# Attention: the probabilities' low half on VectorE, their high half earlier on ScalarE, GpSimd's order changed

### What does this kernel compute?

```python
xn = _layernorm(x)
q = (xn @ Wq.T); k = (xn @ Wk.T); v = (xn @ Wv.T)        # 16, 4 and 4 heads of 128
q = _rms_norm(q, qn_w); k = _rms_norm(k, kn_w)
q = q * cos + _rotate_half(q) * sin
k = k * cos + _rotate_half(k) * sin
q = q * Dh ** (-0.5)
scores = jnp.einsum('bhgtd,bhkd->bhgtk', qg, k)
mask = (dist >= 0) & (dist <= WINDOW)
att = jax.nn.softmax(jnp.where(mask, scores, finfo.min))
ctx = jnp.einsum('bhgtk,bhkd->bhgtd', att, v)
s = ctx @ Wo.T
x = x + s * silu(ffn(xn))
```

### Which lines change?

ScalarE's copy that makes the probabilities' high half moves in each step from behind the query squares to the place before the query copy. The subtraction that makes their low half moves from GpSimd to VectorE, behind the query's low half. GpSimd first normalises the probabilities, then sums and scales the queries, and then the keys.

```diff
# ScalarE
                         s.wait_ge(ctx_done, u.n + 1)
                         nc.scalar.activation(cT[:, HI], ctx_view, ACT.Copy).then_inc(c_hi, 1)
+                    u = unit(j, l, SPLIT, part)
+                    if u:
+
+                        s.wait_ge(normed, u.n + 1)
+                        if not (isinstance(u.n, int) and u.n < 2):
+                            s.wait_ge(p_turn[u.par], turned(u) - 16)
+                        nc.scalar.activation(prow[:, u.par, HI], pr[:, u.par], ACT.Copy).then_inc(p_hi, 1)
                     u = unit(j, l, TURN, part)
...
                         r.then_inc(q_sq, 1)
-                    u = unit(j, l, SPLIT, part)
-                    if u:
-
-                        s.wait_ge(normed, u.n + 1)
-                        if not (isinstance(u.n, int) and u.n < 2):
-                            s.wait_ge(p_turn[u.par], turned(u) - 16)
-                        nc.scalar.activation(prow[:, u.par, HI], pr[:, u.par], ACT.Copy).then_inc(p_hi, 1)
                     t = own(j, l, KEYS, part)
# VectorE
                         nc.vector.tensor_tensor(qT[:, LO], turn_view, qT[:, HI], ALU.subtract).then_inc(q_lo, 1)
+                    u = unit(j, l, SPLIT, part)
+                    if u:
+
+                        v.wait_ge(p_hi, u.n + 1)
+                        nc.vector.tensor_tensor(prow[:, u.par, LO], pr[:, u.par], prow[:, u.par, HI], ALU.subtract).then_inc(p_lo, 1)
                     t = own(j, l, KEYS, part)
# GpSimd
-                def add(first, second, chain):
+                def normalise(first, second, sums, chain, scaled, n, done):
 
                     nc.gpsimd.tensor_tensor(first, first, second, ALU.add).then_inc(chain, 1)
-
-                def scale(first, sums, chain, scaled, n, done):
-
                     p.wait_ge(scaled, n + 1)
                     p.wait_ge(chain, n + 1)
                     nc.gpsimd.tensor_tensor(first.rearrange("p (h d) -> p h d", d=DH), first.rearrange("p (h d) -> p h d", d=DH),
                                             sums.unsqueeze(2).broadcast_to([P, G, DH]), ALU.mult).then_inc(done, 1)
 
                 def steps(j, l, part):
-                    u = unit(j, l, SPLIT, part)
-                    if u:
-
-                        p.wait_ge(p_hi, u.n + 1)
-                        nc.gpsimd.tensor_tensor(prow[:, u.par, LO], pr[:, u.par], prow[:, u.par, HI], ALU.subtract).then_inc(p_lo, 1)
-                    u = unit(j, l, PROJ, part)
-                    if u:
-
-                        p.wait_ge(q_rot, u.n + 1)
-                        add(m1[:, u.g], m2[:, u.par], q_chain)
                     u = unit(j, l, SCORE, part)
...
                     u = unit(j, l, PROJ, part)
                     if u:
-                        scale(m1[:, u.g], ss[:, u.g], q_chain, q_scale, u.n, q_ready)
+
+                        p.wait_ge(q_rot, u.n + 1)
+                        normalise(m1[:, u.g], m2[:, u.par], ss[:, u.g], q_chain, q_scale, u.n, q_ready)
                     t = own(j, l, 0, part)
                     if t:
 
                         p.wait_ge(k_rot, t.tile + 1)
-                        add(km1[:, :], km2[:, :], k_chain)
-                        scale(km1[:, :], kss[:, :], k_chain, k_scale, t.tile, k_ready)
+                        normalise(km1[:, :], km2[:, :], kss[:, :], k_chain, k_scale, t.tile, k_ready)
```

### What does the profiler show before the change?

The page is one execution under the profiler, slowest core; times in us unless marked ns, Lnnn a source line. Parts: engine busy times, 40 slices in busy tenths (PEclk is TensorE's granted clock), DMA queues, the critical chain, the costliest instruction groups (busy, mean ns, idle before and its releaser), DMA issues. The chain is left out here.

```text
span 626.3 us, 13190 instructions
## 1 busy us (share of the span) xinstructions
PE 566.2 (90%) x4160; PEld 374.8 (60%) x4160; DVE 424.2 (68%) x856; ACT 461.7 (74%) x1733; POOL 369.3 (59%) x361
## 2 busy tenths in 40 slices
PE   8979999788899899899899899899898699898985
PEld 3454665556676676676676676676676546464544
DVE  7837745466666666676676776776766567979595
ACT  3737544798898898898888888888888446665644
POOL 3311100578898898898898898898898410011132
PEclk9999999999999999999999999999999899999989
DMA  9996632013244233233233233233233230020203
GB/s 294 219 188 88 68 38 30 9 36 76 52 60 76 50 59 76 50 59 75 50 62 72 50 66 68 50 70 65 50 65 70 51 109 2 2 35 0 35 2 67
DMA packets 96206, 41.39 MB, mean 66 GB/s; under 512 B 83888, under 2 KB 91056, under 8 KB 96048
## 3 DMA queue, kind: packets, MB, share of 16 engines
q1 hardware_dynamic: 91664, 31.05, 23.4%
q0 software_dynamic: 4512, 9.96, 11.2%
HBM read 22.91 MB, written 3.67 MB: 42 GB/s over the span
## 5 line engine op out<-in xcount | busy, mean ns | idle before, releaser
L687 PE MATMUL outb<-wo,cT 128*128 128x256 f16 x768 | 95.5, 275 | 11.0 <-DVE cT L909 10.9
L1026 POOL TENSOR_TENSOR m<-m,l1xn 128x512 f32<-128x512 f32 x64 | 81.4, 1272 | 33.0 <-DVE l1xn L898 33.0
L687 PEld LDWEIGHTS outb<-wo,cT 128*128 128x128 f16 x768 | 74.0, 98 | 33.7 <-DVE cT L909 18.9
L672 PE MATMUL proj<-wq,xnT 128*128 128x512 f16 x384 | 93.4, 379 | 0.7 <-PEq L286 0.6
L817 ACT ACTIVATE sq<-proj 128x128 bf16<-128x128 f32 x256 | 67.4, 278 | 32.9 <-PE proj L672 31.9
L1040 POOL TENSOR_TENSOR hdnT<-pr,hdnT 128x512 f16<-128x512 f32 x64 | 74.2, 1160 | 18.5 <-ACT hdnT L825 17.7
L1050 POOL TENSOR_TENSOR pr<-pr,rden 128x512 f32<-128x512 f32 x64 | 66.8, 1043 | 2.0 <-DVE rden L939 2.0
L1032 POOL TENSOR_TENSOR m<-m,ss 128x512 f32<-128x512 f32 x64 | 66.8, 1043 | 0.4
L894 DVE TENSOR_TENSOR m<-proj,rope 128x512 f32<-128x512 f32 x64 | 43.8, 685 | 24.3 <-ACT sq L817 24.3
L672 PEld LDWEIGHTS proj<-wq,xnT 128*128 (+1 forms) x384 | 37.4, 98 | 32.5 <-issue 0.8
L909 DVE TENSOR_TENSOR cT<-ctxb,cT 128x512 f16<-128x512 f32 x64 | 43.7, 683 | 14.4 <-ACT cT L805 14.4
(11 more groups left out here) (180 smaller groups left out, 1286.7 us busy)
## 6 DMA issues: line engine op xcount, KB each, us to landing
vwin<-vown SPq DMA_DIRECT2D x32, 128.0 KB, 2.6
x_sb<-in_x SPq DMA_DIRECT2D x4, 512.0 KB, 7.4
wq<-in_wq POOLq DMA_DIRECT2D x4, 512.0 KB, 9.5
wo<-in_wo POOLq DMA_DIRECT2D x4, 512.0 KB, 11.1
wf<-in_wf POOLq DMA_DIRECT2D x4, 512.0 KB, 9.8
kT<-kT SPq DMA_DIRECT2D x14, 128.0 KB, 2.8
x<-x_sb SPq DMA_DIRECT2D x3, 512.0 KB, 5.3
x<-y POOLq DMA_DIRECT2D x6, 256.0 KB, 4.7
```

Of the source, the lines that this page charges most:

```text
L672: mm = e.matmul(bk[:, :], k.xnT[:, xs, kd, tokens(u)], w[:, ws, kd, cols], start=(kd == 0 and i == 0), stop=(kd == KD - 1 and i == 2))
L687: mm = e.matmul(out_b[u.b][:, 0:D], cT[:, cs, h].rearrange("p w q -> p (w q)"), k.wo[:, ws, u.g * G + h, :], start=(u.g == 0 and h == 0 an ...
L1026: nc.gpsimd.tensor_tensor(first, first, second, ALU.add).then_inc(chain, 1)
```

### What were the times without the change?

| what | before |
|---|---|
| time, median of 3 (lowest, highest) | 625.45 us (623.42, 628.88) |
| the profiled execution: its time, its span | 628.12 us, 626.3 us |
| busy share: TensorE, ScalarE, VectorE, GpSimd | 90%, 74%, 68%, 59% |
| GpSimd: probabilities' low half (L1040), x64 | 74.2 us, mean 1160 ns |
| GpSimd: rotation's sum (L1026), x64 | 81.4 us, mean 1272 ns |
| GpSimd: normalisation (L1050), x64 | 66.8 us, mean 1043 ns |
| ScalarE: probabilities' high half (L825), x64 | 41.2 us, mean 644 ns |
| ScalarE: query high half (L810), x64 | 38.1 us, mean 595 ns |
| VectorE: query low half (L920), x64 | 43.5 us, mean 680 ns |

### What was predicted before the run?

TensorE was taken to set attention's pace, losing time in two waits a tile. About 0.4 us from the keys and 0.35 from the context made 0.75 us a tile, 12 us over sixteen, giving 613 us, range 604 to 624.

### Faster or slower?

The kernel now needs 1.4% more time.

The changed kernel takes 634.85 us (median of four, 633.10 to 635.11), against 625.77 us for the kernel before beside it. The ratio is 1.0136, with a 95% interval of 1.0088 to 1.0184: slower by 1.4%. The profiled execution has a span of 632.9 us, where that of before has 626.3.

A forecast was written before the change was run, and what follows sets the result against it.

The forecast's parts named there:

- two waits of each tile: TensorE in attention: waits for the keys' and context's low halves, 1.36 us a tile, 22 us over sixteen, the most returnable.
- the keys' wait: TensorE's wait for the keys' low half, 11.8 us before: keys come about 0.4 us earlier, squares at most 0.25 late.
- the price of what was added: VectorE's queue: the moved subtraction takes some 0.7 us per unit, 2.7 us a tile, and VectorE still has room.
- GpSimd would shed 1.16 us: GpSimd's queue: it loses 1.16 us of subtraction and normalises first, 1.3 us earlier than behind the sum.
- The context's wait: TensorE's wait for the context's low half, 7.3 us before: exponentials and context copy move up, VectorE passing on about 0.35.
- The other side named: ScalarE's copy waits for normalisation, VectorE's subtraction delays keys and rotation: 0.5 us lost a tile, 633 us; slower by over 1%: 0.12.

### Why was the prediction wrong?

The prediction was 613 us, with a range of 604 to 624. The changed kernel took 634.85, against 625.77 before it: slower by 1.4% (ratio 1.0136, 1.0088 to 1.0184).

**The main cause** is that the subtraction of the probabilities' low half, moved to VectorE, contends with GpSimd for reads of SBUF. It was the only large instruction of VectorE in attention with both operands in SBUF. It took 1.18 us on average where 0.7 was forecast: 61 of 64 started beside a large GpSimd instruction and ended 0.54 to 0.56 us after it, and the three others took 0.68 to 0.69. It stands in a ring: VectorE's subtraction, rotation and reciprocals, GpSimd's normalisation, ScalarE's early copy, query copy and squares, and VectorE again. With the subtraction replaced by an instruction that reads one SBUF operand and writes the same tile, at the same place and with the same waits, it took 0.67 us and the kernel 619.21 us, 8.6 us less than the kernel before beside it, where the changed kernel was 9.1 us more. In that run the low half holds the rounded probability and not the remainder. The two-operand subtraction is not slower by itself: put behind the reciprocals, where GpSimd is mostly idle, it took 0.66 us in the median. But there it held up GpSimd's normalisation, which took 1.40 us on average in place of 1.04, and the kernel took 630.32 us, still 2.5 more than the kernel before.

**What bounds the kernel.** That TensorE sets the pace and loses nearly all its idle time in two waits of each tile, for the keys' and for the context's low half, was right. The result was decided in these waits: the first grew from 11.8 to 24.5 us between 150 and 470 us, the second shrank from 7.3 to 1.5. That a shorter wait is time won was not sure: with GpSimd's order alone changed, the keys' wait fell from 11.8 to 4.2 us, a new wait of 7.7 us for the transfer that transposes the probabilities took its place, and the time stayed.

**The step that failed** is the price of what was added: "VectorE takes some 0.7 us per unit, 2.7 us a tile, and still has room". 0.7 us is what VectorE's other subtractions of this shape take, with one operand in a matmul's bank. Measured it was 1.18 us per unit, 4.7 us a tile, and up to 1.56 for one instruction. Busy share did not show what matters, since VectorE's instruction stood waiting for GpSimd's and counted as busy. That GpSimd would shed 1.16 us was right; but its key scaling also grew from 1.04 to 1.27 us on average in the changed kernel.

**The context's wait** was forecast to give 0.35 us a tile. It gave (7.3 - 1.5) / 14 = 0.41 us between 150 and 470 us. It went with the early copy, as forecast: with the copy behind the squares the wait was 7.2 to 7.4 us in every run, with the early copy at most 2.9. This step was right.

**The keys' wait** was forecast to give 0.4 us a tile, because the keys' copy no longer stands behind the probabilities' copy. It cost 0.9 us a tile instead. The forecast took it that the normalisation would be nearly done when ScalarE came to the moved copy, so that the squares would start at most 0.25 us late. But the reciprocals run behind the rotation, so the normalisation is late, and ScalarE stood idle for it 45.8 us in 40 waits, 1.1 us each, with the query copy and the squares behind. This is a second step that failed. Even with the one-operand instruction ScalarE waited 27.9 us in 28, and the keys' wait was 10.7 us, near the 11.8 of before. So this gain was hardly there in the cheap case either: of the 12 us forecast, 8.6 us came in that run, mainly by the context's wait, which was gone.

**The other side named** in the prediction, 633 us, came close to the time. It said that ScalarE's copy would wait for the normalisation and that VectorE's subtraction would sit ahead of the keys' low half and the rotation, 0.5 us a tile. It had the right places but not what makes them costly. With the subtraction put back on GpSimd, the early copy still waited and the kernel took 635.92 us; with the copy put back behind the squares and the subtraction left on VectorE it took 632.34, and with the subtraction behind the reciprocals 630.32, against 627.83 for the kernel before beside them. GpSimd's order alone, normalisation before the query sum, took 628.09 us against 627.95 for the kernel before. So with the two-operand subtraction left on VectorE, a change of place recovered a part of the time at most, and only taking the second SBUF operand away made the kernel faster than before: 619.21 us with the early copy, and 623.69 with the copy behind the squares.

**The sum.** TensorE transposes the keys once in each tile, and between the third and the fifteenth transposition a tile takes 23.71 us against 23.37, which gives 0.34 x 12 = 4.1 us. Up to the last transposition the changed kernel is 476.82 - 468.63 = 8.2 us behind in the two profiles: 1.0 us of it before the first one, 1.1 in the next two tiles, 4.1 in the twelve, and 2.0 in the last, where the granted clock dipped (0.94 between 450 and 480 us). The end of the program takes 1.6 us of it back: the spans differ by 6.6 us. The medians differ by 9.1, as the profiled execution of the kernel before (628.12 us) was slower than its median. Fifteen tiles at 0.34 us make 5.1 us of the 9.1; the rest lies before the first tiles, in the clock and between executions.

### What carries over to other kernels?

Before moving an elementwise instruction from GpSimd to VectorE, look at where its operands lie: with two in SBUF, price it by its own time plus what is left of GpSimd's running instruction, not by a row of the same shape that reads PSUM, and expect a GpSimd instruction that is issued beside it to be held up in turn. The delay is counted as busy time of the one that is held up, so look for it in the spread of one line's durations. Before moving an instruction forward in an engine's queue into idle time, check that its input is ready there, by the end of the producer in the same step; otherwise all that stands behind inherits the wait. A move that costs in one setting can pay in another, as the early copy did here, so try it with the suspected cost taken out before blaming it.

### What did the runs show of the hardware?

Contention between VectorE and GpSimd acts by whole instructions. In the changed kernel 61 of 64 subtractions ended 0.54 to 0.56 us after the GpSimd instruction that was running when they started. GpSimd's additions of 128x256 that were issued beside one took 1179 ns on average where they took 734 before, and with the subtraction behind the reciprocals it was the normalisation that took 1405 ns in place of 1043. A reduction with one operand in SBUF had none of it: 674 ns on average, 672 to 677 between 150 and 470 us.

The same waits did not always bring the same clock. With the low half back on GpSimd, TensorE waited in each tile about 0.6 us for the transposing transfer and, 0.8 us of context products later, 0.9 to 1.2 us for the keys. The windows view of two tiles of that run:

```profile
264.74:266.74 2.00, 0.83 (x6) 0.50 (x6) 0.89 (x3) 2.00 (x13) 1.78 (x2) 1.00 0.00 0
266.74:268.74 2.00, 1.63 (x19) 1.37 (x20) 2.00 (x7) 1.28 (x6) 0.57 (x1) 1.00 0.55 104
...
312.00:314.00 2.00, 0.83 (x6) 0.50 (x6) 0.89 (x3) 2.00 (x13) 1.79 (x2) 1.00 0.00 0
314.00:316.00 2.00, 1.63 (x15) 1.52 (x16) 2.00 (x7) 1.29 (x6) 0.56 (x1) 0.72 0.54 103
316.00:318.00 2.00, 2.00 (x8) 1.04 (x7) 1.20 (x3) 1.12 (x2) 1.86 (x3) 0.50 0.16 28
```

In both TensorE was busy 0.83 of 2 us. In the first the granted clock stayed at 1.00, in the second it went to 0.50, the lower of its two levels (1.2 GHz). Of the thirteen tiles that begin between 167.81 and 453.28 it fell in two. What sets these two apart no run here shows. The tile at 309.89 took 335.18 - 309.89 = 25.29 us, where its neighbours took 23.6. Twelve tiles of that run with this one average 23.79 us, the eleven others 23.65. So part of its 635.92 us is the lower clock, and the rest of its excess is the waits.
